# The 95 blocks of an expert stage: looped, or written out on every engine

**Trace summary.** How to read it: one execution, slowest core, us unless ns; L and a number is a source line. 1 busy time by engine, 2 the same in 40 slices (tenths; PEclk the granted TensorE clock), 3 DMA queues, 4 the chain that set the end, 5 groups by cost and what they waited for, 6 DMA issues and landing times. The chain is left out here.

```text
span 1473.4 us, 25277 instructions
## 1 busy us (share of the span) xinstructions
PE 1151.3 (78%) x7838; PEld 669.0 (45%) x7839; DVE 853.7 (58%) x3205; ACT 545.0 (37%) x1005; POOL 642.0 (44%) x680
## 2 busy tenths in 40 slices
PE   3284898898898897888897878750698999999980
PEld 2041653653653653653653633520454555555540
DVE  6468774875875865855854854343344554555542
ACT  3323246245345344344354344330232333333330
POOL 2200355644644753743752643754133444444440
PEclk9577899999999999998999889785799999999995
DMA  9713634935936936836836725535999999777769
GB/s 337 165 35 51 205 117 114 318 115 118 321 107 130 334 114 129 314 102 130 293 99 128 253 85 180 181 112 205 395 358 352 247 271 200 139 135 137 135 96 342
DMA packets 137634, 279.85 MB, mean 190 GB/s; under 512 B 15165, under 2 KB 50693, under 8 KB 137162
## 3 DMA queue, kind: packets, MB, share of 16 engines
q1 hardware_dynamic: 74170, 120.97, 28.0%
q10 hardware_dynamic: 44304, 115.09, 22.9%
q0 software_dynamic: 19072, 42.68, 14.6%
HBM read 174.75 MB, written 117.32 MB: 198 GB/s over the span
## 5 line engine op out<-in xcount | busy, mean ns | idle before, releaser
L1741 PE MATMUL bank<-ring,xT 128*128 x1140 | 218.0, 328 | 17.4 <-issue 13.2
L530 POOL TENSOR_TENSOR chunks<-chunks 128x512 f16<-128x512 f32 (+1 forms) x192 | 192.1, 1030 | 71.2 <-ACT chunks L681 71.1
L1203 DVE CUSTOM_DVE_ANT_0 probs<-bank,mask_q 128x256 f16<-128x256 f32 x512 | 189.6, 419 | 29.6 <-issue 27.7
L1662 POOL DMA_INDIRECT acc_dram<-y,index x95 | 147.9, 1557 | 29.6 <-issue 20.8
L657 ACT ACTIVATE probs<-bank 128x1024 f32<-128x1024 f32 x128 | 128.4, 1027 | 74.4 <-PE bank L919 66.1
L1741 PEld LDWEIGHTS bank<-ring,xT 128*128 128x128 f16 x1140 | 107.5, 97 | 100.6 <-issue 58.3
L897 PE MATMUL bank<-k_stack,q_stack 65*128 65x256 f16 x512 | 108.3, 297 | 55.2 <-DMA q_stack<-q_dram 29.4
L1772 PE MATMUL bank<-ring,hT 128*128 x475 | 118.0, 379 | 0.5 <-DVE hT L1905 0.5
L916 PE MATMUL bank<-mask_k,ident 128*128 128x512 f16 x256 | 99.9, 390 | 20.5 <-DMA q_stack<-m_dram 12.1
L1661 POOL TENSOR_TENSOR last_nothing<-ones 1x1 f16<-1x1 f16 x95 | 18.4, 194 | 213.6 <-ACT y L1693 114.0
L1005 PE MATMUL bank<-late,w1t 128*128 128x256 f16 x704 | 102.4, 294 | 3.4 <-ACT late L705 3.3
(11 more groups left out here) (246 smaller groups left out, 2161.0 us busy)
## 6 DMA issues: line engine op xcount, KB each, us to landing
w_dram<-chunks ACTq DMA_DIRECT2D x66, 640.0 KB, 3.5
ring<-w_dram SPq DMA_DIRECT2D x32, 1280.0 KB, 10.9
x_rows<-xs_dram ACTq DMA_DIRECT2D x95, 264.0 KB, 4.7
chunks<-gu ACTq DMA_DIRECT2D x64, 384.0 KB, 4.8
xs_dram<-zeros_dram SPq DMA_DIRECT2D x8, 1056.0 KB, 15.0
q_stack<-q_dram SPq DMA_DIRECT2D x32, 256.0 KB, 8.0
chunks<-da ACTq DMA_DIRECT2D x32, 256.0 KB, 5.4
chunks<-db ACTq DMA_DIRECT2D x64, 128.0 KB, 5.3
```

Source lines behind the costliest of these rows:

```text
L530: ins = pool.tensor_tensor(dst, src, high, ALU.subtract)
L1203: last = dve.tensor_tensor_reduce(out=biased_scores[:, 2 * (u % 2) + r], in0=bank[:, 6 + u % 2, r * SEQ:(r + 1) * SEQ], in1=mask_q[:, qt, ...
L1662: pool.indirect_dma_start(out=acc_dram[u % 2], out_offset=bass.IndirectOffsetOnAxis(ap=index[:, u], axis=0), in_=y32[:, u % XBUFS, :], in_ ...
L1741: last = pe.matmul(bank[:, 2 + u % 2, 0:GU], xT[:, u % XBUFS, lp, ft, :], columns(slot, ft // 2, rp, ft % 2 * GU, GU), start=(ft == 0 and ...
```

**Timings so far.**

| what | value |
|---|---|
| median of 3 runs | 1468.89 us (1468.68 to 1473.44) |
| profiled execution, its own time | 1475.13 us |
| span of the profile | 1473.4 us |
| TensorE busy (matmuls) | 1151.3 us, 78%, 7838 instructions |
| VectorE, ScalarE, GpSimd busy | 853.7, 545.0, 642.0 us |
| mean granted TensorE clock | 0.904 of full |
| DMA | 137634 packets, 279.85 MB, mean 190 GB/s |
| of these, queues of kind "instruction" | 47 packets, 0.77 MB, and 41 packets, 0.34 MB |

**Task.**

```python
x = x + xattn0(layernorm(x), ctx, masks)      # 8 x 256 tokens, 512 wide
x = x + ternary_ffn(layernorm(x))
x = x + xattn1(layernorm(x), ctx)
# the stage that the change touches: 32 experts, top 4, H = 512, I = 192
x1 = layernorm(x).reshape(-1, H)
probs = softmax(x1 @ router_w.T)
rw, sel = top_k(probs, 4); rw = rw / rw.sum(-1)
for e in range(32):
    w_tok = sum(where(sel == e, rw, 0.0), axis=-1)
    h = silu(x1 @ gw[e].T) * (x1 @ uw[e].T)
    acc = acc + w_tok[:, None] * (h @ dw[e].T)
x = x + acc
```

**Modification.** Every engine's block loop is written out in full. With the block's number always a plain integer, each wait compares with a constant, and each column of the tables of places, slots, experts and valid rows is a fixed one. The two values that depend on the data (where the rows start, which ring slot holds the weights) are still loaded into registers for every block.

```diff
-    def every_block(eng, step):
-        for n in range(UNROLL):
-            step(n, n, True, True, True)
-        with eng.Fori(1, LOOPED // UNROLL) as i:
-            for u in range(UNROLL):
-                step(UNROLL * i + u, u, True, True, True)
-        for n in range(LOOPED, NBLK):
-            step(n, n % UNROLL, n + 1 < NBLK, n + AHEAD < NBLK, False)
-
-    def added(eng, n, u, back):
-        if isinstance(n, int):
-            if n >= back:
-                eng.wait_ge(acc_done[n % 2], ((n - back) // 2 + 1) * 16)
-        else:
-            eng.wait_ge(acc_done[u % 2], (n - u) * 8 + (u // 2 - back // 2 + 1) * 16)
+    def every_block(step):
+        for n in range(NBLK):
+            step(n, n % UNROLL, n + 1 < NBLK, n + AHEAD < NBLK, n + AHEAD + XBUFS < NBLK)
+
+    def added(eng, n, back):
+        if n >= back:
+            eng.wait_ge(acc_done[n % 2], ((n - back) // 2 + 1) * 16)
...
# ScalarE, load_x
-                row = act.value_load(place_i[0:1, bass.ds(n, 1)], min_val=0, max_val=EXPERTS * CAP - P)
+            row = act.value_load(place_i[0:1, n:n + 1], min_val=0, max_val=EXPERTS * CAP - P)
...
# TensorE, weights
-            value = pe.value_load(slot_i[0:1, bass.ds(n, 1)], min_val=RING, max_val=RING * EXPERTS + RING - 1)
+            value = pe.value_load(slot_i[0:1, n:n + 1], min_val=RING, max_val=RING * EXPERTS + RING - 1)
...
# TensorE, the blocks
-        for n in range(UNROLL):
-            slot = step(n, n, slot, True, True)
-        with pe.Fori(1, LOOPED // UNROLL) as i:
-            slot, _ = weights(UNROLL * i)
-            for u in range(UNROLL):
-                slot = step(UNROLL * i + u, u, slot, True, True)
-        slot, _ = weights(LOOPED)
-        for n in range(LOOPED, NBLK):
+        for n in range(NBLK):
             slot = step(n, n % UNROLL, slot, n + 1 < NBLK, n + AHEAD < NBLK)
...
# VectorE, meta
-            dve.scalar_tensor_tensor(out=match[:, u % 2], in0=x_expert[:, u % XBUFS], scalar=eid_f[:, bass.ds(n, 1)],
+            dve.scalar_tensor_tensor(out=match[:, u % 2], in0=x_expert[:, u % XBUFS], scalar=eid_f[:, n:n + 1],
...
-            dve.tensor_scalar(index[:, u % UNROLL], x_token[:, u % XBUFS], valid[:, bass.ds(n, 1)],
-                              idle[:, bass.ds(n, 1)], ALU.mult, ALU.add)
+            dve.tensor_scalar(index[:, u % UNROLL], x_token[:, u % XBUFS], valid[:, n:n + 1],
+                              idle[:, n:n + 1], ALU.mult, ALU.add)
```

More of the change, by code:

```diff
@@ L1521, in expert_layer @@
     UNROLL, AHEAD, XBUFS = 8, 3, 4
-    LOOPED = (NBLK - AHEAD - XBUFS) // UNROLL * UNROLL
-    assert LOOPED == NBLK - AHEAD - XBUFS
     Y_READY, Y_OUT = 1, 2
@@ L1656, in add_rows @@
             pool.wait_ge(s["y_out"], n + 1 + Y_OUT)
-            if not isinstance(n, int) or n > 0:
+            if n > 0:
                 pool.wait_ge(s["held"], n)
-            added(pool, n, u, 2)
+            added(pool, n, 2)
             pool.tensor_tensor(pool_nothing[:], ones16[0:1, 0:1], ones16[0:1, 0:1], ALU.add).then_inc(s["held"], 1)
@@ L1664, in add_rows @@
                 compute_op=ALU.add).then_inc(acc_done[u % 2], 16)
-        every_block(pool, lambda n, u, *_: add_rows(n, u))
+        every_block(lambda n, u, *_: add_rows(n, u))
     @block.scalar
@@ L1670, in load_x @@
         def load_x(n, u):
-            if isinstance(n, int) and n < XBUFS:
-                row = act.value_load(place_i[0:1, n:n + 1], min_val=0, max_val=EXPERTS * CAP - P)
-            else:
+            if n >= XBUFS:
                 act.wait_ge(s["x_turned"], n - XBUFS + 1)
                 act.wait_ge(s["meta_done"], n - XBUFS + 1)
-                row = act.value_load(place_i[0:1, bass.ds(n, 1)], min_val=0, max_val=EXPERTS * CAP - P)
+            row = act.value_load(place_i[0:1, n:n + 1], min_val=0, max_val=EXPERTS * CAP - P)
             act.dma_start(x[:, u], xs_dram[bass.ds(row, P)]).then_inc(x_loaded[u], 16)
@@ L1690, in weigh @@
             act.wait_ge(s["meta_done"], n + 1)
-            added(act, n, u, XBUFS)
+            added(act, n, XBUFS)
             act.activation(y32[:, u % XBUFS], bank[:, 6 + u % 2, :], ACT.Identity,
@@ L1708, in _ @@
         gate(0, 0)
-        every_block(act, step)
+        every_block(step)
         for pair in range(TILES // 2):
@@ L1719, in turn @@
             pe.wait_ge(x_loaded[u % XBUFS], loads(n, u % XBUFS))
-            if isinstance(n, int) and 2 <= n < AHEAD:
+            if 2 <= n < AHEAD:
                 pe.wait_ge(s["xT_ready"], n - 1)
@@ L1880, in meta @@
         def meta(n, u):
-            added(dve, n, u, UNROLL)
-            dve.scalar_tensor_tensor(out=match[:, u % 2], in0=x_expert[:, u % XBUFS], scalar=eid_f[:, bass.ds(n, 1)],
+            added(dve, n, UNROLL)
+            dve.scalar_tensor_tensor(out=match[:, u % 2], in0=x_expert[:, u % XBUFS], scalar=eid_f[:, n:n + 1],
                                      in1=x_weight[:, u % XBUFS], op0=ALU.is_equal,
                                      op1=ALU.mult).then_inc(s["matched"], 1)
-            dve.tensor_scalar(index[:, u % UNROLL], x_token[:, u % XBUFS], valid[:, bass.ds(n, 1)],
-                              idle[:, bass.ds(n, 1)], ALU.mult, ALU.add)
+            dve.tensor_scalar(index[:, u % UNROLL], x_token[:, u % XBUFS], valid[:, n:n + 1],
+                              idle[:, n:n + 1], ALU.mult, ALU.add)
             dve.wait_ge(s["matched"], n + 1)
@@ L1923, in _ @@
         low(0, 0)
-        every_block(dve, step)
+        every_block(step)
         for pair in range(TILES // 2):
```

**Effect.** New time over old: 0.9916, so faster.

| what | before | after |
|---|---|---|
| median of 20 runs each | 1471.43 us (1466.15 to 1477.21) | 1459.43 us (1452.20 to 1472.09) |
| ratio after / before | | 0.9916, 95% interval 0.9897 to 0.9936 |
| span of the profiled execution | 1473.4 us | 1461.3 us |
| expert stage: its first instruction at | 1024.9 us | 1017.8 us |
| first to last copy of turned hidden rows (blocks 0 to 94) | 378.6 us | 373.1 us |

The kernel is 12.0 us faster by the medians, 0.84% by the ratio.

The account below looks back on a forecast made before the run. The prediction took transfers to bound the expert stage until about 1210 us and TensorE later. It summed 1468.9 - 10.2 (loop edges) + 1.5 (written-out blocks) to about 1460 us, range 1453 to 1468 us.

Parts of the forecast that it names:

- the part bound by transfers: Expert stage until about 1210 us: TensorE's edges hide behind the accumulating transfers and bytes stay the same, counted as 0.
- The edges' price: Expert stage where TensorE binds: 6 loop edges of 1.7 us idle each come off the end, 10.2 us saved.
- written-out blocks give back 0 to 3 us: Expert stage: some 52 blocks, each up to 0.06 us slower written out than in the loop, charged as 1.5 us.
- The rival: Expert stage: TensorE waits a dozen times, about 2 us each, for code fetches; 24 us lost, near 1483 us; slower 0.10.

**Why the prediction was right in its total, and which step missed.**

The main cause of the gain is TensorE's own instruction stream in the last part of the expert stage. With TensorE alone written out the kernel took 1459.59 us against 1472.75 us, all of the gain; with every other engine written out and TensorE left in its loop it took 1472.56 us, none of it. The forecast was 1460 us, 1453 to 1468, and the kernel took 1459.43 us, by terms that were not all right. That it came within 1 us is luck: it started from 1468.9 us, the median of three runs, where 20 runs gave 1471.43, and took off 8.7 us where 12.0 were measured. Within the 8.7 us two more errors offset each other: the edges were put at 10.2 us and brought 6.2 in the late part, from block 56 on, and the blocks were put at a loss of 1.5 us and brought a gain of 3.5 there.

- **Where the stage is bound.** The forecast counted nothing for the part bound by transfers. No run contradicts it, and none shows it to the microsecond: up to block 56 the stage took 231.2 and 232.5 us with TensorE looped, and 235.3, 229.8 and 227.2 us with it written out, means of 231.8 and 230.8 in a scatter of 8 us. Of the 12.0 us, 9.7 stand in the late part; where the other 2.3 lie is open. The handover comes later when TensorE is faster: in the first profile of the change single blocks still take 5.3 to 6.1 us between blocks 28 and 42, while in the profile of before, edges apart, none behind block 24 takes more than 4.5.
- **The edges' price.** An edge is where one turn of eight blocks ends and the next begins. The forecast took 1.70 us for each of six edges, 10.2 us in all. Its own trace has that price only four times: the gaps at the edges are 1.23, 1.08, 1.71, 1.70, 1.72 and 1.71 us, and 0.73 us at the exit of the loop. From block 56 on, where each trace repeats, the looped kernel takes 147.5 us and the written-out one 137.8: 9.7 us. Three turns and the exit of the loop make 6.2 us of that (5.51, 5.53, 5.53 and 4.54 us for the blocks over them, each less 3.74 for a block inside the body).
- **The step that failed: written-out blocks give back 0 to 3 us.** The forecast read 3.82 us off the first written-out block behind the loop and 3.72 us off one inside it, and charged 1.5 us. Written-out blocks take 3.64 us. The 3.82 us block stood right behind the loop's exit, and inside the loop, too, the two blocks behind each edge are slow, with 3.87 to 3.94 and 3.81 to 3.82 us. The trace of before already had the right price, 3.64 us, two blocks further on (1418.20 - 1414.56). The term has the other sign: 32 looped blocks at about 0.10 us less, 3.3 us, and 0.2 us behind the loop's exit are the remaining 3.5 us of the 9.7.
- **What an edge consists of.** It was called the loop's edge as if the jump cost 1.7 us. The larger part is a second load of the ring slot (the number that says where a block's weights lie), which the loop's head needed because nothing carried the value over. Put back into the written-out code alone, without a branch, that load made the kernel 6.0 us slower by the medians (1466.97 against 1461.00 us, with intervals that touch) and returned 5.1 of the late part's 9.7 us. Taken out of the loop alone, by carrying the slot in a register, it brought 1463.69 us against 1473.26 us, and the gap at the edge fell from 1.70 to 0.30 us: that is what the jump costs by itself. The two don't simply add up. At the exit, where the same two loads stand and the jump is not taken, the gap is 0.73 us; behind a taken jump late in the stage the second load took 0.93 to 0.95 us, against 0.31 at the exit. Why it is slow there is open.
- **Why a register operation costs at all.** In the loop's body TensorE's queue has one more operation ahead of each slot load, mostly one of 36 ns, 0.10 us from its start to the next. Between the last down matmul and the next block's first gate matmul lie 0.315 us in the looped trace and 0.215 in the written-out one. A loop of two turns of forty blocks, which keeps the arithmetic, still ran late blocks in 3.72 us or more. So the arithmetic goes with the 0.10 us; that this one operation makes the queue just late enough to show is read off the trace and was not tried alone.
- **The rival.** Fetching the longer program was feared at 24 us. The fetches happen (28 packets on queue 8 in place of 7), but they cost TensorE nothing visible: its issue waits at the gate matmuls fall from 13.2 to 1.0 us over the stage, also where the DMA share is full. A fetch does cost where a jump forces it: with two turns of forty blocks TensorE's branch lasted 5.19 us at the one back edge, with a 16 KB packet of its instructions arriving meanwhile, its matmuls stood still for 6.45 us and the block took 11.66 us, and that kernel took 1476.74 us against 1473.26 us of before. The Trainium skill, Runtime: NRT & Kernel Launch, section Instruction fetch mechanics, says that prefetch is sequential and that a taken branch out of a window of two pages forces a fetch. The traces agree for forty blocks. For eight blocks, some 600 instructions or about 2.4 packets of 16 KB, more than two pages, no fetch followed, and here the measurement decides.
- **The branch's own record.** The Trainium skill, Advanced Engine Details and Errata, section Control Flow Timing, gives about 108 ns for a compare-and-branch. Here its record is 208 ns in the median: 207 to 243 ns for the nine taken ones and 76 ns for the one that leaves the loop.

The profiled pair alone would have misled: it shows 12.1 us, of which 7.1 lie ahead of the stage, in code that is the same. Over eight profiles the stage begins between 1014.4 and 1019.9 us in the four kernels with TensorE written out and between 1020.0 and 1025.9 us in the four with its loop. Whether part of that is the code's work is open. Stage times alone say 379.6 us looped (378.6, 380.5) against 368.6 us with TensorE written out (373.1, 367.6, 365.0): 11.0 us, near the 12.0 of the medians. Why the blocks bound by transfers scatter by 8 us was not tried.

**What to carry to other kernels.**

When TensorE shows short gaps called issue at a loop's edge, read its queue's own rows there before blaming the jump: a value loaded again at the head of each turn can be most of it, and carrying it in a register got about half of what writing everything out gets here, 5.0 of 9.7 us in the late part. Write out only the engine that sets the pace; the others gained nothing here. And look at the back edge before lengthening a loop's body half-way: eight blocks or all ninety-five ran well here, forty paid a fetch of its code at the back edge, 7.9 us, more than the late part's gain of 4.7.

**What the runs showed of the hardware that was not expected.**

- A back edge over a body of eight blocks on TensorE moved no instruction packet (none on queue 8 between 1130 and 1400 us) and, with the slot carried in a register, left a gap of 0.30 us; one over forty blocks fetched 16 KB and left 6.45 us.
- Straight code fetched about 16 KB per 3.4 blocks (28 packets for 95 blocks) with DMA engines at a share of 1.05, and TensorE didn't wait for it.
- The same slot load on TensorE's queue took 0.31 us in the median and up to 0.99 us. The second of two in a row took 0.93 to 0.95 us behind a taken branch late in the stage, 0.31 us where the branch was not taken, and, from 1270 us on, 0.30 to 0.36 us in code without one. What holds it was not measured.
- A compare-and-branch on TensorE's queue lasted about 0.21 us where its target was there and 5.19 us where its code had to be fetched.
